# Four graph attention layers on eight cores: heads combined in pairs, column maxima taken in columns, the last graph in halves, and new written-out orders

## The chip, the cores and the metric

One Trainium2 chip, all 8 of its cores, each with its own engines: TensorE (PE, matrix products and transposes), VectorE (DVE), ScalarE (ACT), GpSimd (POOL), and SyncE (SP), which here only issues transfers. The batch of 32 graphs is cut into 4 graphs for each core; weights and the adjacency matrix go to every core. The metric is device microseconds (us) of the slowest core; the median of the runs is compared.

## The reference

```python
def layernorm(x): return (x - mean(x)) / sqrt(var(x) + 1e-5)
def gat(h, f1, f2, mask):                       # one head
    e = leaky_relu(f1[:, None] + f2[None, :], 0.2)
    return softmax(where(mask, e, -inf)) @ h
# x: (32, 512, 256) float32, adj: (512, 512)
# layer 0: out = relu(x @ W1 + b1)  (512 wide); gat without a mask, 1 head; elu, elu, + out
#          out = relu(out @ W2 + b2) (256 wide); gat with adj, 1 head; elu, elu, + out, relu
# layer 1: 8 heads of 32; softmax also weighted by (adj + 1e-6) ** softplus(beta); @ W_out.T
# layer 2: 4 heads of 64, adj mask, elu
# layer 3: 4 heads of 64, adj mask, elu
# after each layer: x = layernorm(x + layer(x))
```

The kernel numbers five attention stages: 0 and 1 (the two of layer 0, "wide", one head), 2 (layer 1, 8 heads), 3 and 4 (layers 2 and 3, 4 heads each).

## The kernel before

Nodes lie in 4 tiles of 128 (NT), features along the free axis. A leaky ReLU under an exponential is the larger of two products of a row and a column factor, so the weights of a head need no exponential of a 512 x 512 matrix.

**Stages 0 and 1.** `spread` (lines 1534 to 1545) turns one score column and then the other into a 128 x 512 matrix in a PSUM bank, four transposes each; DVE's `score` reduces the first to its maximum over 512 columns (line 924). `wide_weights` builds the weights and `wide_out` multiplies by them.

**Stages 2 to 4.** `h` makes the products of a node tile with the weights and with the score columns. `rows` turns all 2H score columns into rows (line 1531), ACT copies them to SBUF (line 1302), SP writes the H rows f1 to DRAM (`fw`, line 748) and reads each back spread over 128 partitions (`f1`, line 756, a ring of 5 buffers). DVE takes the maximum of the rows (line 907), puts it on a diagonal (line 910), and TensorE's `score` spreads it; two subtractions and a bound follow (lines 940, 941, 944). `step` on ACT makes a 0/1 matrix per head, four instructions per head (line 1359); `T` and `N` on DVE mask it (lines 1103, 1096, 1110). `products` (line 1062), `rest1` (line 1070) and `rest2` (line 1077) split the values into three bfloat16 parts. `heads` and `heads_n` on TensorE multiply (line 1611, `head_product`): in stages 3 and 4 a head needs a product with T and one with N, in stage 2 one with T and the shared `all_v` (line 1646). Each job has one of 8 PSUM banks. `combine` on DVE then takes each head on its own: three instructions of 132 elements in stage 2 (lines 1135, 1137, 1143), two of 260 elements in stages 3 and 4 (lines 1140, 1143). `quotient` (lines 1157, 1159) divides by the softmax sums in two halves of two node tiles; `elu` on ACT, `residual3` and `stats` on DVE, `rstd` on POOL (a power, line 821) close the layer, and for the output `shift` on DVE (line 1049), `norm` on ACT (line 1403) and `store_y` on POOL (line 812).

**Setup.** ACT loads the attention vectors as single rows; TensorE multiplies them by a column of ones to spread them over the partitions (`att`, line 1499, six products), and DVE's `score_weights` (lines 851, 854) multiplies the weights by them from PSUM. `mean` (`products`, line 1446) adds the two halves of a weight matrix over the partitions by two matrix products for each of stages 2 to 4.

**Order.** Nothing is scheduled at run time. `SCHEDULE` holds one list of steps for each engine, `graph:step.indices`, for TensorE with the bank behind a slash. An engine takes its steps strictly in that order and waits at each for its semaphores; a bank is taken over when the step that empties its last job has run (`emptied`). The first graphs run their early stages while later graphs load; at the end only graph 3's stages 3 and 4, with those of graphs 1 and 2, are left.

Of the kernel before, what the change touches and what calls it, by code (L numbers as in the profile page):

```python
# [54 lines left out]
        0:fw.2 0:f1.2.3 0:f1.2.1 0:f1.2.2 0:f1.2.0 0:f1.2.7 0:f1.2.4 0:f1.2.5 0:f1.2.6 0:fw.3 0:f1.3.0 0:f1.3.1 0:f1.3.3  # L55
        0:f1.3.2 1:fw.2 1:f1.2.0 1:f1.2.1 1:f1.2.6 1:f1.2.2 1:f1.2.5 1:f1.2.4 1:f1.2.3 0:fw.4 0:f1.4.0 0:f1.4.1 0:f1.4.2
        1:f1.2.7 0:f1.4.3 2:fw.2 2:f1.2.0 2:f1.2.2 2:f1.2.1 2:f1.2.3 2:f1.2.6 1:fw.3 2:f1.2.5 2:f1.2.4 2:f1.2.7 1:f1.3.1
        1:f1.3.2 1:f1.3.3 1:f1.3.0 2:fw.3 2:f1.3.1 2:f1.3.0 2:f1.3.3 2:f1.3.2 3:fw.2 3:f1.2.0 3:f1.2.1 3:f1.2.3 3:f1.2.2
        3:f1.2.7 3:f1.2.6 3:f1.2.4 3:f1.2.5 1:fw.4 1:f1.4.0 1:f1.4.2 1:f1.4.1 1:f1.4.3 3:fw.3 3:f1.3.1 3:f1.3.0 3:f1.3.3
        3:f1.3.2 2:fw.4 2:f1.4.2 2:f1.4.1 2:f1.4.0 2:f1.4.3 3:fw.4 3:f1.4.0 3:f1.4.3 3:f1.4.1 3:f1.4.2""",  # L60
    "tensor": """
        0:mlp1.0/0 0:mlp1.1/1 0:mlp1.2/2 0:bias/3 0:att.0/4 0:att.1/5 0:att.2/6 0:mlp1.3/7 1:mlp1.0/0 1:mlp1.1/1
        0:h.0.0.0/2 0:h.0.1.0/3 0:h.0.2.0/4 0:h.0.3.0/5 0:att.3/7 0:att.4/0 0:att.5/1 1:mlp1.2/2 1:mlp1.3/6 0:h.0.0.1/3
        0:mean.2/4 0:priorT.0/5 0:priorT.1/7 0:priorT.2/2 0:h.0.1.1/6 0:h.0.2.1/0 0:h.0.3.1/3 1:h.0.0.0/4 0:spread.0/15
        1:h.0.1.0/7 1:h.0.2.0/2 0:wide_out.0.0/6 0:den/0 0:wide_out.0.1/3 0:rden/4 1:h.0.3.0/1 0:wide_out.0.2/5
        0:wide_out.0.3/7 1:h.0.0.1/2 0:priorT.3/6 1:h.0.1.1/0 0:mlp2.0/3 0:mlp2.1/4 1:h.0.2.1/1 0:h.1.0/5 0:h.1.1/7
        0:h.1.2/2 0:h.1.3/6 0:res.0/0 0:res.1/3 0:spread.1/41 0:mean.3/5 0:mean.4/7 1:h.0.3.1/2 2:mlp1.0/6 1:spread.0/41
        0:wide_out.1.0/5 0:wide_out.1.1/7 0:wide_out.1.2/2 0:wide_out.1.3/4 1:wide_out.0.0/0 1:wide_out.0.1/1 0:xT.2/35
        1:den/7 0:h.2.0/2 0:h.2.1/4 0:h.2.2/3 0:h.2.3/5 1:rden/7 1:wide_out.0.2/2 0:rows.2/0 1:wide_out.0.3/1
        0:score.2/4 2:mlp1.1/3 2:mlp1.2/5 1:mlp2.0/7 1:mlp2.1/2 2:mlp1.3/0 0:all_v.0/1 0:heads.2.0.0/4 0:heads.2.0.1  # L70
        0:all_v.1/1 0:all_v.2/6 0:heads.2.1.0/3 0:heads.2.1.1 0:heads.2.2.0/5 0:all_v.3/7 0:heads.2.2.1 1:res.0/2
        0:heads.2.3.0/0 0:heads.2.3.1 0:heads.2.4.0/1 0:heads.2.5.0/6 1:h.1.0/4 1:h.1.1/3 0:heads.2.4.1 0:heads.2.5.1
        1:h.1.2/5 0:heads.2.6.0/7 0:heads.2.6.1 1:res.1/0 0:heads.2.7.0/1 0:heads.2.7.1 1:h.1.3/6 2:h.0.0.0/4
        1:spread.1/35 0:oT/71 2:h.0.1.0/6 0:wout.0/4 0:wout.1/3 2:h.0.2.0/5 0:xT.3/71 1:wide_out.1.0/6 0:h.3.0/4
        1:wide_out.1.1/3 1:wide_out.1.2/5 1:wide_out.1.3/7 0:h.3.1/2 0:h.3.2/1 0:h.3.3/6 2:h.0.3.0/4 0:rows.3/0
        1:xT.2/35 2:h.0.0.1/7 0:score.3/2 1:h.2.0/1 1:h.2.1/6 2:h.0.1.1/4 1:h.2.2/0 1:h.2.3/3 2:h.0.2.1/5 2:h.0.3.1/7
        0:heads.3.0.0/2 0:heads_n.3.0.0/1 0:heads_n.3.1.0/6 0:heads_n.3.0.1 0:heads_n.3.1.1 0:heads.3.0.1
        0:heads_n.3.2.0/0 0:heads_n.3.2.1 2:spread.0/43 1:rows.2/5 0:heads_n.3.3.0/7 0:heads_n.3.3.1 0:heads.3.1.0/2
        0:heads.3.1.1 0:heads.3.2.0/1 0:heads.3.3.0/6 0:heads.3.2.1 0:heads.3.3.1 2:wide_out.0.0/0 2:wide_out.0.1/4
        2:den/3 1:score.2/5 0:xT.4/72 3:mlp1.0/1 0:h.4.0/6 0:h.4.1/3 0:h.4.2/5 0:h.4.3/7 3:mlp1.1/2 3:mlp1.2/6  # L80
        0:rows.4/3 2:rden/5 1:all_v.0/7 1:all_v.1/3 0:score.4/0 1:all_v.2/5 1:all_v.3/4 1:heads.2.0.0/7 1:heads.2.1.0/0
        1:heads.2.0.1 1:heads.2.2.0/3 1:heads.2.1.1 1:heads.2.2.1 2:wide_out.0.2/5 2:wide_out.0.3/4 1:heads.2.3.0/7
        1:heads.2.4.0/0 1:heads.2.5.0/3 1:heads.2.3.1 1:heads.2.4.1 1:heads.2.5.1 1:heads.2.6.0/5 1:heads.2.6.1
        2:mlp2.0/4 0:heads.4.0.0/7 0:heads.4.1.0/0 0:heads.4.0.1 0:heads.4.1.1 0:heads.4.2.0/3 0:heads.4.2.1 2:mlp2.1/5
        0:heads.4.3.0/4 0:heads.4.3.1 0:heads_n.4.0.0/5 0:heads_n.4.1.0/1 0:heads_n.4.2.0/2 0:heads_n.4.0.1
        0:heads_n.4.1.1 0:heads_n.4.2.1 2:res.0/6 0:heads_n.4.3.0/5 0:heads_n.4.3.1 2:h.1.0/7 2:res.1/0 1:heads.2.7.0/3
        2:h.1.1/4 1:heads.2.7.1 2:h.1.2/1 2:h.1.3/2 3:mlp1.3/5 2:spread.1/74 3:h.0.0.0/3 3:h.0.1.0/1 1:oT/25 3:h.0.2.0/7
        3:h.0.3.0/4 1:wout.0/3 1:wout.1/1 3:h.0.0.1/2 1:xT.3/57 2:wide_out.1.0/4 2:wide_out.1.1/3 2:wide_out.1.2/1
        2:wide_out.1.3/2 3:h.0.1.1/6 3:h.0.2.1/5 3:h.0.3.1/0 2:xT.2/74 1:h.3.0/3 2:h.2.0/1 2:h.2.1/2 2:h.2.2/6 2:h.2.3/5
        3:spread.0/07 2:rows.2/4 1:h.3.1/3 1:h.3.2/1 1:h.3.3/2 2:score.2/6 1:rows.3/5 3:wide_out.0.0/0 3:wide_out.0.1/7  # L90
# [1617 lines left out]
```

## Time and profile before

| what | value |
|---|---|
| median of 3 runs | 549.94 us (549.45 to 592.16) |
| profiled execution: span of the slowest core (core 0) | 548.3 us |
| spans of the 8 cores | 541.3 to 548.3 us |
| granted TensorE clock, mean of core 0 | 0.966 |
| TensorE matmul busy | 502.1 us (92%) |
| VectorE busy | 418.4 us (76%), 864 instructions |
| ScalarE busy | 373.1 us (68%), 715 instructions |
| GpSimd busy | 29.4 us |
| DMA | 29.67 MB |

The profiled execution is known by its span alone; what lies around it is taken as the 1.6 us between 548.3 and the median. Busy shares are averages over stages whose limits differ, so the tables of stretches are the ones to read. "idle before ... <-releaser" in a row is how long the engine stood still ahead of it and what ended that.

### The profile page before, as it was taken

The page shows a single profiled execution, that of the slowest core. Times are in us where ns is not written, and L with a number is a line of the kernel's source. Part 1 is how long each engine was busy: PE and PEld are TensorE (multiplying, and loading weights), DVE is VectorE, ACT ScalarE, POOL GpSimd, SP SyncE. Part 2 cuts the span into 40 slices and gives each one's busy share as a digit, 9 for nine tenths or more (in the row PEclk, how much of TensorE's full clock was granted, in tenths as well). Part 3 has the DMA queues.
Part 4 walks back from the last instruction along what each step waited for, and adds up shares of the span by engine and source line. Part 5 has one row for each costly group of instructions (what it writes and reads, how often), then busy time and mean ns, then how long its engine had stood idle before and what let it go on. Part 6 is the DMA issues. An engine that isn't in the chain of part 4 may idle for free.

```text
span 548.3 us, 14744 instructions; the slowest of 8 cores (541.3 to 548.3 us)
## 1 busy us (share of the span) xinstructions
PE 502.1 (92%) x6156; PEld 394.0 (72%) x6156; DVE 418.4 (76%) x864; ACT 373.1 (68%) x715; POOL 29.4 (5%) x40
## 2 busy tenths in 40 slices
PE   4999999998999999999999999999998998958770
PEld 2468558663898896677888868669997987958770
DVE  0686434757485788999384498988999989999994
ACT  0462344476947875779637779896978989794644
POOL 1000000000001000100001000010000001001002
PEclk9889999999999999899999999999998999988895
DMA  8911000004201205002002042111004021300202
GB/s 177 294 47 40 1 1 1 0 3 94 99 3 39 78 2 136 1 4 99 2 2 77 0 120 60 60 38 56 27 3 136 22 79 32 109 22 2 80 4 115
DMA packets 17840, 29.67 MB, mean 54 GB/s; under 512 B 4775, under 2 KB 6059, under 8 KB 17774
## 3 DMA queue, kind: packets, MB, share of 16 engines
q1 hardware_dynamic: 15872, 22.42, 14.3%
q0 software_dynamic: 1584, 5.77, 3.5%
q8 instruction: 49, 0.80, 0.6%
q10 hardware_dynamic: 318, 0.54, 0.5%
q14 instruction: 17, 0.14, 0.1%
HBM read 26.49 MB, written 2.23 MB: 52 GB/s over the span
## 4 chain that ended last, share of the span: by engine, by line
PE 60%; DVE 18%; ACT 11%; issue 5%; DMA 4%; POOL 1%; SPq 0%; POOLq 0%; DVEq 0%; ACTq 0%
PE bank L1446 38%; PE bank L1611 10%; ACT tm L1359 8%; PE bank L1646 3%; PE bank L1437 2%; DMA f_rows<-f_dram 2%; PE bank L1667 2%; DVE moments L1036 2%; DVE nm L1110 1%; DVE tm L1096 1%; PE bank L1543 1%; DMA w<-in_L_gnn_mlp_w_dram 1%; PE bank L1499 1%; DVE regionB L1062 1%; DVE regionB L1070 1%
## 5 line engine op out<-in xcount | busy, mean ns | idle before, releaser
L1359 ACT ACTIVATE tm<-f_rows,steep 128x512 bf16<-128x512 f32 (+1 forms) x256 | 160.2, 711 | 21.8 <-DMA f_rows<-f_dram 15.5
L1611 PE MATMUL bank<-regionB,tm 128*128 128x66 bf16 (+1 forms) x1536 | 53.4, 196 | 7.1 <-DVE rec L1157 6.3
L1611 PEld LDWEIGHTS bank<-regionB,tm 128*128 128x128 bf16 (+1 forms) x1536 | 52.4, 98 | 10.4 <-issue 7.9
L1446 PE MATMUL bank<-wx,regionA 128*128 128x256 f32 (+2 forms) x224 | 52.1, 380 | 0.0
L1103 DVE TENSOR_TENSOR tm<-tm,priorT 128x2048 bf16<-128x2048 bf16 x32 | 38.8, 1220 | 14.9 <-ACT tm L1359 14.9
L1446 PEld LDWEIGHTS bank<-wx,regionA 128*128 128x128 f32 x224 | 41.7, 189 | 6.7 <-issue 1.0
L1446 PE MATMUL bank<-regionA 128*128 128x512 f32 x96 | 42.8, 595 | 0.0
L821 POOL TENSOR_TENSOR moments<-moments,minus_half 128x4 f32<-128x4 f32 x16 | 19.8, 1239 | 337.2 <-DVE moments L1042 337.2
L1611 PE MATMUL bank<-regionA,tm 128*128 128x66 bf16 (+1 forms) x768 | 27.1, 195 | 5.2 <-DVE regionA L1070 3.4
L1446 PEld LDWEIGHTS bank<-regionA 128*128 128x128 f32 x96 | 17.7, 190 | 19.2 <-issue 18.9
L1611 PEld LDWEIGHTS bank<-regionA,tm 128*128 128x128 bf16 (+1 forms) x768 | 25.9, 98 | 6.2 <-issue 3.5
L1611 PE MATMUL bank<-regionC,nm 128*128 128x65 bf16 x768 | 26.3, 194 | 0.4 <-issue 0.4
L1611 PEld LDWEIGHTS bank<-regionC,tm 128*128 128x128 fp8e4 x768 | 24.9, 96 | 2.2 <-issue 1.9
L1611 PE MATMUL bank<-regionC,tm 128*128 128x65 bf16 x768 | 26.0, 193 | 0.5 <-DVE regionC L1070 0.5
L1611 PEld LDWEIGHTS bank<-regionC,nm 128*128 128x128 fp8e4 x768 | 25.1, 97 | 1.0 <-issue 0.5
L1446 PE MATMUL bank<-xTA,w 128*128 128x512 f32 x48 | 25.5, 673 | 0.0
L1096 DVE TENSOR_TENSOR tm<-tm,mask 128x512 int32<-128x512 int32 x32 | 21.8, 686 | 4.3 <-ACT tm L1359 4.3
L851 DVE TENSOR_TENSOR regionB<-wx,bank 128x512 f32<-128x512 f32 (+1 forms) x10 | 9.0, 898 | 17.9 <-PE bank L1499 17.6
L1446 PE MATMUL bank<-regionA,w 128*128 128x512 f32 x48 | 22.1, 600 | 0.3 <-DVE regionA L994 0.2
L1110 DVE TENSOR_TENSOR nm<-mask,tm 128x512 int32<-128x512 int32 x32 | 21.6, 685 | 0.5
L1446 PE MATMUL bank<-hvB,regionB 128*128 128x259 f32 x96 | 21.6, 381 | 0.0
L1646 PE MATMUL bank<-regionB,priorT 128*128 128x264 bf16 x144 | 19.4, 287 | 2.0 <-DVE regionB L1070 1.5
(252 smaller groups left out, 1028.7 us busy)
## 6 DMA issues: line engine op xcount, KB each, us to landing
f_rows<-f_dram SPq DMA_DIRECT2D x64, 256.0 KB, 3.8
xTA<-in_xT_dram POOLq DMA_DIRECT2D x3, 512.0 KB, 4.5
xB<-in_x_dram POOLq DMA_DIRECT2D x3, 512.0 KB, 4.3
wx<-in_L_gnn_W_fc_dram SPq DMA_DIRECT2D x2, 512.0 KB, 9.3
tm<-in_adj_dram SPq DMA_DIRECT2D x1, 1024.0 KB, 7.6
out_dram<-tC POOLq DMA_DIRECT2D x2, 512.0 KB, 3.4
w<-in_L_gnn_mlp_w_dram ACTq DMA_DIRECT2D x2, 256.0 KB, 6.7
xTC<-in_xT_dram SPq DMA_DIRECT2D x2, 256.0 KB, 5.5
```

Of the source, the lines that this page charges most:

```text
L821: gp.tensor_tensor(mem.rstd[:, :], mem.ve[:, :], minus_half[:, :], ALU.pow).then_inc(ly.rstd_ready.sem, 1)
L851: dve.tensor_tensor(out.rearrange("p (k n) -> p k n", k=2), x, part_of.unsqueeze(1).broadcast_to([P, 2, N]), ALU.mult).then_inc(scored.sem, 1)
L1036: dve.bn_stats(mem.bn[:, t, :], t_in[:, t, :]).then_inc(done.sem, 1)
L1096: dve.tensor_tensor(x, x, mask8[:, :].bitcast(I32), ALU.bitwise_and).then_inc(L[l].T_ready.sem, 1)
L1103: dve.tensor_tensor(x, x, mask, ALU.min).then_inc(L[l].T_ready.sem, 1)
L1110: dve.tensor_tensor(nm8[nm_slot[r, job]].bitcast(I32), mask8[:, :].bitcast(I32), tm8[tm_slot[r, ("T", l, h)]].bitcast(I32), ALU.bitwise_xo ...
L1359: act.activation(out, f1_rows[f1_slot[r, ("f1", l, h)]][:, :], ACT.Relu, scale=STEEP, bias=at(l, r).steep[:, t, h:h + 1]).then_inc(L[l].st ...
L1437: last = pe.transpose(out[:, n * P:(n + 1) * P], src[:, t, k * P:(k + 1) * P], ident[:, :])
L1446: last = pe.matmul(out[:, 0:n], lhsT(k), rhs(k), start=(k == 0), stop=(k == K - 1))
L1611: last = pe.matmul(out[:, t * n:(t + 1) * n], w[:, j, t * P:(t + 1) * P], x, start=(t == 0 and j == 0 and part == 0), stop=(t == NT - 1 an ...
L1646: last = pe.matmul(out[:, 0:n].rearrange("p (h f) -> p h f", h=8), priorT[:, j, t * P:(t + 1) * P], x[:, :, 1, :], start=(part == 0 and j ...
L1667: last = pe.matmul(out[:, n * D:(n + 1) * D], B_of(r).xT[:, k, t * P:(t + 1) * P], woT[:, k, :], start=(k == 0), stop=(k == KD - 1))
```

## The change

- **Pairs of heads.** `jobs_of` gives the banks of two heads at once (`/34`), `begin_pair` waits until both are empty, and `combine` reads both banks by one access pattern. Each combine instruction covers two heads: 84 `combine` steps for 160. The matrix products are the same ones.
- **Maxima.** Stages 2 to 4: DVE takes the maximum over the 4 node tiles inside each partition, `peak` turns these 128 x H numbers, DVE reduces 128 of them, and `score` is a transpose. Stages 0 and 1: a new step `top` reduces the column the same way, `spread.k.0` is one transpose for four, and the maximum is over 128 columns for 512. f1's weights carry a minus sign, so one subtraction serves both score columns of stages 2 to 4.
- **One instruction for two.** `products` in stages 3 and 4, the reciprocal of `quotient`, and `elu` and `residual3` of stage 4 for graphs 0 to 2 take both halves together. The parts of stages 3 and 4 are laid out by side, so N's side can start before T's.
- **Weights.** The attention vectors come from DRAM already spread over 128 partitions; the six `att` products are gone. `wx_sum` adds two weight halves on DVE (3 instructions), and `mean` is one product for two.
- **Graph 3.** In stages 3 and 4 f1 is spread by TensorE into a bank (`spread1`, four transposes per head, 8 heads) in place of the way through DRAM; in stage 4 the products, the combination, `quotient`, `elu`, `stats`, `rstd` run in two halves of two node tiles; DVE normalises the last two tiles by itself; the output goes out as one transfer of two tiles and two of one tile, from SP and ACT.
- **Other.** The stores move from POOL to SP. `xT` and `oT` are cut by node tiles instead of features. An early copy on ACT sets its table. `mlp1` of graph 0 goes in two parts. A step `warm` is in the code, but no order names it. All five orders are new.

```diff
-SCHEDULE: sync 76 steps, tensor 446, vector 673, scalar 344, gpsimd 28
+SCHEDULE: sync 71 steps, tensor 486, vector 599, scalar 356, gpsimd 25
+        0:mlp1.0.0/0 0:mlp1.1.0/1 0:mlp1.2.0/2 0:mlp1.0.1 0:bias/3 0:mlp1.1.1 0:mlp1.2.1 0:mlp1.3.0/4 0:mlp1.3.1
+        0:h.0.0.0/5 0:h.0.1.0/6 1:mlp1.0/7 0:h.0.2.0/3 1:mlp1.1/0 0:h.0.3.0/1 0:h.0.0.1/2 1:mlp1.2/4 0:h.0.1.1/7
+        0:h.0.2.1/5 0:h.0.3.1/6 1:mlp1.3/3 0:spread.0.0/1 0:spread.0.1/0 1:h.0.0.0/2 1:h.0.1.0/7 0:wide_out.0.0/5
...
+        0:score_weights.0.0 0:score_weights.0.1 0:score_weights.1 0:score_weights.2 0:top.0 0:score.0.0 0:score.0.1
...
+        3:combine.4.1.1.1 3:residual3.4.0.1 3:quotient.4.1 2:shift.4 3:residual3.4.1.0 3:stats.4.0
+        3:residual3.4.1.1 3:stats.4.1 3:shift.4 3:norm.4""",
...
+            sp.dma_start(att_rows[:, 1024:1536], a_hand.rearrange("n o -> (n o)").partition_broadcast(P)).then_inc(wx_loaded[1], 16)
...
                 def rows(r, l, part):
                     if part == 0:
-                        dve.wait_ge(ly.rows_out.sem, ly.rows_out.upto(r, 1))
-                        ins = dve.tensor_reduce(mem.mx[0:2 * H, :], at(l, r).fr, AX.X, ALU.max)
+                        dve.wait_ge(ly.h_ready.sem, ly.h_ready.upto(r, 4))
+                        _, f2 = score_columns(l, r)
+                        ins = dve.tensor_reduce(mem.top[:, 0:H], f2.rearrange("p t h -> p h t"), AX.X, ALU.max)
                     else:
-                        ins = dve.tensor_scalar(mem.dg[0:2 * H, 0:H], ident[0:2 * H, H:2 * H], mem.mx[0:2 * H, 0:1],
-                                                None, ALU.mult)
+                        dve.wait_ge(*is_ready(("peak", l), r))
+                        ins = dve.tensor_reduce(mem.mx[0:H, :], bank(("peak", l), r)[0:H, 0:P], AX.X, ALU.max)
...
-                        dve.tensor_tensor(mem.u2[:, :, 0:H], f2, M, ALU.subtract).then_inc(done.sem, 1)
-                        dve.tensor_tensor(mem.z[:, :, 0:H], f1, M, ALU.add).then_inc(done.sem, 1)
+                        dve.tensor_tensor(mem.zu[:, :, :, :], both, M, ALU.subtract).then_inc(done.sem, 1)
...
-                def combine(r, l, h, part):
+                def combine(r, l, pair_of, part, half=None):
+                    q = st.q[:, :, ts, 0:W]
+                    num = st.vh[:, ts, h * W:(h + 2) * W].rearrange("p t (b f) -> p b t f", b=2)
+                    def side(name, a, n):
+                        b0, b1 = (bank_of[r, (name, l, h + x, *at_half)] for x in range(2))
+                        return psum[:, b0:b1 + 1:b1 - b0, 0:nt * n * W].rearrange(
+                            "p b (t a f) -> p b t a f", t=nt, a=n)[:, :, :, a, :]
...
+                def norm(r, l):
+                    for t in (2, 3):
+                        dve.tensor_scalar(t_io[:, t, :], t_io[:, t, :], mem.mv[:, t, 0:1], mem.rstd[:, t:t + 1],
+                                          ALU.subtract, ALU.mult).then_inc(L[l].norm_steps.sem, 1)
...
-                def att(r, i):
...
-                    products(("mean", l), r, KD, lambda k: ones[:, :], lambda k: wx[l][:, k, :], D + 2 * HEADS[l])
+                    products(("mean", l), r, 1, lambda k: ones[:, :], lambda k: wx_sum(l), D + 2 * HEADS[l])
...
+                def begin_pair(job, r):
+                    name, l, h, *half = job
+                    begin((name, l, h + 1, *half), r)
+                    return begin(job, r)
```

## Rows read from the trace of the kernel before

**Rows 1.** Stretches: bounds, length, busy PE, PEld, DVE, ACT, POOL (us), clock, DMA, GB/s
```profile
13.70:41.00 27.30, 27.30 (x83) 15.26 (x82) 21.77 (x28) 15.45 (x23) 0.78 (x1) 0.87 0.61 171
51.00:340.00 289.00, 284.70 (x2758) 215.46 (x2757) 199.27 (x407) 195.49 (x384) 11.57 (x12) 0.99 0.14 39
340.00:400.00 60.00, 58.91 (x816) 47.06 (x813) 55.12 (x113) 50.39 (x95) 2.69 (x2) 1.00 0.13 41
400.00:470.00 70.00, 64.69 (x1154) 57.19 (x1152) 66.98 (x155) 60.91 (x122) 4.39 (x4) 0.98 0.21 63
470.00:532.60 62.60, 49.73 (x1298) 47.60 (x1294) 60.97 (x128) 41.83 (x78) 2.93 (x2) 0.92 0.12 37
```

**Rows 2.** Chain that ended last: start, us, what
```profile
16.56 2.68 PE bank L1499 x6
33.19 2.13 PE bank L1499 x6
50.98 0.87 PE bank L1543 x8
...
120.07 1.46 DMA f_dram<-rows
```

**Rows 3.** Timeline of the setup: start, us, engine, line, operation
```profile
14.34 10.61 SPq L735 DMA_DIRECT2D wx<-in_L_gnn_W_dram  x4
...
42.23 1.08 PE L1446 MATMUL bank<-wx,ones 128*128 128x272 f32 x4
```

**Rows 4.** DMA issues of the first 60 us: size of one, us to landing
```profile
wx<-in_L_gnn_W_dram SPq DMA_DIRECT2D x4, 128.0 KB, 8.1
```

**Rows 5.** Timeline of DVE, one head's combination in stage 2, and the next one's start
```profile
340.11 0.28 DVE L1135 TENSOR_TENSOR qB<-hvB,bank 128x132 f32<-128x132 f32 x1
340.43 0.29 DVE L1137 TENSOR_TENSOR qB<-qB,z 128x132 f32<-128x132 f32 x1
340.76 0.29 DVE L1143 TENSOR_TENSOR hvB<-bank,qB 128x132 f32<-128x132 f32 x1
340.97 0.28 DVE L1135 TENSOR_TENSOR qB<-hvB,bank 128x132 f32<-128x132 f32 x1
```

**Rows 6.** Timeline of DVE, combinations in stage 4
```profile
518.66 0.42 DVE L1143 TENSOR_TENSOR hvB<-bank,qB 128x260 f32<-128x260 f32 x1
519.00 0.42 DVE L1140 TENSOR_TENSOR qB<-bank,z 128x260 f32<-128x260 f32 x1
```

**Rows 7.** Timeline of DVE, maximum and diagonal of stage 4, graph 3
```profile
508.10 0.67 DVE L907 TENSOR_REDUCE mx<-rows 8x1 f32<-8x512 f32 x1
508.81 0.22 DVE L910 TENSOR_SCALAR dg<-ident,mx 8x4 f32<-8x4 f32 x1
508.95 0.42 DVE L1140 TENSOR_TENSOR qB<-bank,z 128x260 f32<-128x260 f32 x1
```

**Rows 8.** DVE in 340 to 532.6, line by line: L907, L1135, L1143, L1157
```profile
340.00:532.60 192.60, 4.04 (x6) 0.96 0.16 48
340.00:532.60 192.60, 3.98 (x14) 0.96 0.16 48
340.00:532.60 192.60, 13.96 (x38) 0.96 0.16 48
340.00:532.60 192.60, 2.98 (x14) 0.96 0.16 48
```

**Rows 9.** Timeline of the end
```profile
533.41 0.43 DVE L1143 TENSOR_TENSOR w<-bank,zbA 128x260 f32<-128x260 f32 x1
534.83 0.63 ACT L1341 ACTIVATE w<-hpA 128x512 f32<-128x512 f32 x1 [1.69 <-DVE hpA L1159]
540.19 1.00 POOL L821 TENSOR_TENSOR moments<-moments,minus_half 128x4 f32<-128x4 f32 x1 [4.50 <-DVE moments L1042]
541.43 2.07 ACT L1403 ACTIVATE w<-w,moments 128x256 f32<-128x256 f32 x4 [1.14 <-DVE moments L1049]
544.04 0.75 POOL L812 DMA_DIRECT2D out_dram<-w  x1 [2.10 <-issue]
```

More of the change, by code:

```diff
@@ L238 @@
+        3:rstd.4.0 3:rstd.4.1""",
 }
@@ L279, in kind_of @@
     name, *at = job
-    if name in ("bias", "att", "mean", "priorT"):
+    if name == "peak":
+        return ("M", at[0])
+    if name in ("warm", "bias", "mean", "priorT"):
         return ("setup",)
@@ L358, in sb @@
             return ctx.enter_context(nc.sbuf_tensor(name, shape, dt))
-        banks = [ctx.enter_context(nc.psum_tensor(f"bank{b}", [P, 512], F32)) for b in range(BANKS)]
+        psum = ctx.enter_context(nc.psum_tensor("banks", [P, BANKS, 512], F32))
+        banks = [psum[:, b, :] for b in range(BANKS)]
         def bank(job, g):
@@ new lines, in mean, with xT, mlp1 @@
+                    products(("mean", l), r, 1, lambda k: ones[:, :], lambda k: wx_sum(l), D + 2 * HEADS[l])
+                def xT(r, l, q):
+                    pe.wait_ge(L[l - 1].t_ready.sem, L[l - 1].t_ready.upto(r, q + 1))
+                    transposes(("xT", l, q), r, stage_at(l - 1, r).t, [(t, k) for k in range(KD) for t in (2 * q, 2 * q + 1)])
+                def mlp1(r, c, only=None):
+                    job = ("mlp1", c)
+                    out = bank(job, r) if only == 1 else begin(job, r)
+                    if c == 0 and r:
+                        pe.wait_ge(*x_loaded.through(r))
+                    for k in range(KD) if only is None else (only,):
+                        if r == 0:
@@ L1485, in bias, with warm @@
+                    if only != 0:
+                        end(job, last)
+                def warm(r):
+                    out = begin(("warm",), r)
+                    for n in range(24):
+                        last = pe.transpose(out[:, n % 4 * P:(n % 4 + 1) * P], ident[:, :], ident[:, :])
+                    end(("warm",), last)
                 def bias(r):
                     out = begin(("bias",), r)
-                    pe.wait_ge(first_rows_loaded, 16 * 3)
+                    pe.wait_ge(first_rows_loaded, 16 * 2)
@@ L1547, in score, with spread1 @@
+                def spread1(r, l, h):
+                    N, x, out = WIDTH[l], values(l, r), begin(("spread1", l, h), r)
+                    pe.wait_ge(L[l].h_ready.sem, L[l].h_ready.upto(r, 4))
+                    for t in range(NT):
+                        last = pe.transpose(out[:, t * P:(t + 1) * P], x[:, t, N + h:N + h + 1].broadcast_to([P, P]), ident[:, :])
+                    end(("spread1", l, h), last)
                 def score(r, l):
@@ L1669, in wout @@
                     end(("wout", q), last)
-                return {"bias": bias, "mean": mean, "att": att, "spread": spread, "priorT": priorT_out, "xT": xT, "mlp1": mlp1, "h": h, "rows": rows, "score": score, "den": den, "rden": rden,
+                return {"warm": warm, "bias": bias, "mean": mean, "spread": spread, "spread1": spread1, "peak": peak, "priorT": priorT_out, "xT": xT, "mlp1": mlp1, "h": h, "rows": rows, "score": score, "den": den, "rden": rden,
                         "wide_out": wide_out, "mlp2": mlp2, "res": res, "heads": heads, "heads_n": heads_n, "all_v": all_v,
```

877 lines of the change are left out of this document (484 added, 393 removed).

## The prediction

> **What bounds the kernel now.** I first read the page's share by slices and then the table of stretches [rows 1], looking in each row for the engine that leaves least of its length free. From 51 to 340 us TensorE works 284.7 of 289.0 us while VectorE and ScalarE are busy for 199 and 195: TensorE's amount of work is the time there. From 340 on VectorE is full: 55.1 of 60, 67.0 of 70, 61.0 of 62.6. TensorE is still nearly full up to 470 (58.9 of 60, 64.7 of 70) and only then falls to 49.7 of 62.6. After the last product at 532.6 comes a tail of one instruction after the other [rows 9]. So there are three places, each with its own currency: TensorE time in front, VectorE time behind (with TensorE right below it), latency at the end. The chain of waits names the parts of the first that the change touches [rows 2], the timelines what one step costs on VectorE [rows 5 to 7].
>
> **Front, in TensorE time.** The six `att` products go: 2.68 + 2.13 = 4.8 us [rows 2]. Around them the granted clock averages 0.87 over 27.3 us [rows 1], which is 3.5 us lost between the levels of 1.2 and 2.4 GHz; the one-row products of `bias` ahead of them stay, so I take half, 1.8, and keep 0 and 3.5 as ends. `mean`: four records in 1.08 us [rows 3] become two, three times: 1.6. `spread`: eight transposes in 0.87 us [rows 2] are 0.109 each; three go in each of 8 stages, 7 of them in front: 2.3. Six of the twelve `peak` transposes lie in front: minus 0.7. `wx_sum` costs VectorE three short instructions that lie beside a third of free VectorE time. Sum 9.8, ends 8.0 and 11.5. The latencies of graph 0 do not shrink with it: its row still goes through DRAM (1.46 us for the write alone, rows 2), and 4.3 us of TensorE idle stand there already [rows 1]. A front with less other work covers such waits worse, so I take three quarters, 7.4; lower end 2.
>
> **Back, in VectorE time from 340 on.** What an instruction costs in a full queue is its distance to the next start, not its duration.
> Maxima: 508.10 to 508.95 is 0.85 us [rows 7]. In its place stand a reduction of 16 numbers and one of 128 from PSUM. The nearest row, an instruction of 132 elements, takes 0.21 to the next independent start [rows 5]; with 0.1 for the small one and a wait I take 0.35. That saves 0.5, six times [rows 8]: 3.0 (ends 2.2 and 3.6).
> Combination, stage 2: a head takes 340.11 to 340.97 = 0.86 us [rows 5], a pair 1.72. From 132 to 260 elements the duration grows from 0.29 to 0.42 [rows 5, 6], 1.0 ns an element, so three instructions of 264 take 0.86 + 3 x 0.13 = 1.25. Saved 0.47 for each of 7 pairs (14 heads, rows 8): 3.3.
> Combination, stages 3 and 4: 0.34 from start to start [rows 6], four are 1.36; two of 520 elements are 2 x (0.34 + 0.26) = 1.20. Of the 38 last instructions [rows 8], 14 are stage 2's and 4 are the heads that graph 3 now does in halves; 20 heads are 10 pairs at 0.16: 1.6. Reading across two banks could be slower than one; no row has it, I take no loss.
> Reciprocals: 14 at 0.21 [rows 8], 6 go: 1.3. `products` loses 14 instructions, the score subtraction 7, `residual3` 4; the start cost in rows 6 is 0.34 - 0.26 = 0.08, so 25 of them give 2.0.
> Sum 11.2, ends 7 and 15. Cover: before 470 TensorE's free time is only 1.1 + 5.3 = 6.4 us [rows 1], and two thirds of the 11.2 (7.5) fall there. TensorE becomes the limit before all is cashed: I take 5 there and 3.7 behind, 8.7. The 32 `spread1` transposes add 3.5 us to TensorE, in a stretch where it has 12.9 free; they take the DRAM way out of graph 3's last two stages. VectorE is what these wait for, so I count nothing for it. The stores and `f1` leave SP and POOL freer; neither queue sets a time now.
>
> One rule bears on this sum. The Trainium skill, "VectorE: DVE Perf Modes", section "The DRAIN you can't avoid", says that the next instruction cannot start before the pipe of the last has emptied. By it every removed instruction would give back its whole fixed part, here 0.42 - 0.26 = 0.16, and terms of 1.6 and 2.0 would be 3.2 and 4.0, 3.6 us more. The trace does not agree for independent neighbours: 0.42 long, 0.34 apart [rows 6]. The sum goes by the trace.
>
> **End.** From the last combination (533.41) to 548.3 are 14.9 us [rows 9]. To the power on POOL at 540.19 go 6.8, mostly four tiles through VectorE; with half of them left behind the last products, that is about 4.4. `shift`, four tiles on ScalarE and the issue, 541.19 to 544.79, are 3.6; two VectorE instructions of one tile (0.42 is the nearest, an instruction of 260 elements, rows 6) and an issue of about 0.5 make 1.3. The landing took 3.5; a smaller transfer may take down to the 1.46 of rows 2 or just as long. Graph 3's stage 4 has about 0.5 us of added small instructions. I take 2.4 + 2.3 - 0.5 = 4.2, ends 2 and 6.5.
>
> **Sum.** 7.4 + 8.7 + 4.2 = 20.3 off the profiled span of 548.3 gives 528.0; the median stands 1.6 above the span, so 529.6: I say 530.
>
> **Rivals.**
> *All of it is cashed*, and the orders, which are new throughout, also take out waits: 11.5 + 15 + 6.5 = 33 off, 517. For it: TensorE idles 10.7 us between 51 and 470 that an order can remove. Against: before 470 two engines are within 6 us of full.
> *The score weights come late.* SP needed 10.61 us to issue four loads [rows 3], which landed after 8.1 [rows 4]. Now the spread vectors, 2688 x 4 x 128 bytes = 1.38 MB, are added, 8 us at the 171 GB/s of rows 1, and `top.0` stands behind `score_weights.2` in VectorE's order. Stage 2's weights were in at about 14.3 + 5.3 + 8.1 = 27.7; with up to 8 more and some 3 of VectorE work that is 39. TensorE asks for `spread.0` at about 41: 51.0 [rows 2] less 2.7 and 2.1 of `att` and two graph 1 steps that now come later. The margin is 2 us; each us past it costs one. Five late: 535.
> *The orders give it back.* The instructions go, but each engine's list is new, a fixed list turns any misjudged length into a wait, and `combine` waits for the second head. Gains of 20 shrink to 1 to 7: 543 to 549. Against: a third of the saving is work taken off an engine that is full whatever the order.
> *Pairs starve TensorE of banks (slower).* `begin_pair` needs two empty banks, and the first head's bank is held until the second is multiplied and the pair combined. There are 48 pair slots, 12 a graph. If TensorE waits through one pair's combination, 1.25 us, at a slot, it loses that in front of 470, where it has no slack. Sixteen such slots eat the 20; all 32 before 470 cost 40 and give 530 + 40 = 570. Against: the orders alternate pairs over other banks, and a pair in stage 2 keeps TensorE busy far longer than its 1.25 us.
> That the change does not do what it says I give no chance apart: the steps left out are countable, and a step without effect falls under the third.
>
> **Chances.** Forecast (522 to 537) 0.50; all cashed 0.15; late weights 0.10; given back 0.18; starved 0.07. Over 2% faster, about what a measurement of this kernel tells from no change, is under 539: forecast, all cashed and most of the third, 0.74. Within 2%: 0.20. Over 2% slower (above 561): 0.06, nearly all of the last. The range from 515 to 546 leaves out the last rival, half of the given back and the far end of the second, about 0.2.
>
> **What would show it.** No products at `att`; matmuls right behind `bias` at 0.43 us a record, not 0.85; `spread.0` about 10 us earlier. TensorE's busy time about 6 less in all. VectorE's busy time near 400, with pairs at 264 elements near 0.42 and 520 elements near 0.69. In the stretches, TensorE full until some 330 and VectorE after. The last combination less than 11 us before the end. It is wrong if TensorE idles in front on a bank that a `combine` holds, if VectorE waits at `score_weights`, or if the tail shows ScalarE or POOL between the last product and the store as long as now.

## The result, and the profile after

**Time.** The kernel after takes 518.49 us (median of 4 runs, 517.25 to 522.81), beside 549.7 us for the kernel before on the same chip. The ratio is 0.946, with an interval of 0.941 to 0.950: 5.4% faster, about 30 us. A second measurement, on the chip of the last experiments, gave the same ratio (0.946, 0.944 to 0.949) with 518.16 us. The forecast was 530 us and its range 515 to 546. The time lies in the range, 12 us below the forecast, and on the number of the rival in which all is cashed (517). In some executions a die is disturbed and the time some per cent longer; they are left out of all ratios, and where few others remain, these are named one by one.

The profiled execution took 517.25 us, its span is 515.4 us (548.3 before). First the page, its busy times:

```profile
span 515.4 us, 14558 instructions; the slowest of 8 cores (506.5 to 515.4 us)
PE 487.1 (95%) x6138; PEld 385.9 (75%) x6138; DVE 396.4 (77%) x759; ACT 366.1 (71%) x706; POOL 27.4 (5%) x37
```

TensorE was busy for 502.1 us before and VectorE for 418.4. So 15 of the 32.9 us of span are TensorE's own work. The rest is free time between its first and its last product (what busy time, start and end leave of the span), which fell from 23.6 to 10.4 us (minus 13.2), an end that is 3.8 shorter, and a start that is 0.9 shorter. Of the 13.2 us of free time, 9.7 lie behind 470 us. About half of the 15 us of work is the clock. In slices of 10 us, busy time multiplied by the missing share of the granted clock makes some 11 us in the kernel before (3.4 ahead of 41 us, 1.7 at 220, 5.8 behind 400) and 3.6 in the kernel after; this is an estimate. Here are the stretches of the kernel after, with the columns of [rows 1]:

```profile
13.70:41.00 27.30, 27.30 (x109) 19.73 (x108) 18.45 (x28) 9.91 (x22) 1.49 (x2) 1.00 0.75 190
51.00:340.00 289.00, 283.98 (x2902) 214.41 (x2901) 200.31 (x385) 204.56 (x399) 9.16 (x9) 0.99 0.15 40
340.00:400.00 60.00, 59.85 (x896) 50.63 (x895) 57.59 (x116) 53.17 (x106) 6.16 (x6) 1.00 0.20 59
400.00:470.00 70.00, 67.94 (x1468) 62.25 (x1465) 68.40 (x121) 62.45 (x121) 2.92 (x2) 1.00 0.15 45
```

Three things stand in them, each against its row in [rows 1]. The granted clock of the first stretch was 0.87 and is 1.00. From 340 to 470 us TensorE was free for 1.1 + 5.3 us and is now free for 0.15 + 2.06. VectorE is free for 2.4 + 1.6 us there: two engines are full together. The front, 51 to 340, is as full as it was.

The second place to look is TensorE's timeline at the start (start, busy, line, shape, count):

```profile
8.72 2.64 PE L1633 MATMUL banks<-xTC,w 128*128 128x512 f32 x5
11.29 1.49 PE L1651 MATMUL banks<-ones,rows 1*128 1x1 f32 x12
12.71 3.70 PE L1633 MATMUL banks<-xTC,w 128*128 128x512 f32 x8
```

Eight records behind `bias` take 3.70 us, 0.46 each at the granted clock of 1.00. `spread.0` starts at 36.99; it was 50.98 before [rows 2].

Third, the combinations on VectorE (by form: count, busy us, mean ns):

```profile
L1264 DVE TENSOR_TENSOR zbA<-w,banks 128x264 f32<-128x264 f32 x4 | 1.7, 428 | 0.1
L1269 DVE TENSOR_TENSOR qB<-banks,zu 128x520 f32<-128x520 f32 x4 | 2.8, 688 | 0.0
```

The two durations are those the prediction gave (0.42 and 0.69). So the size of an instruction over two banks was foreseen well. What such a saving is worth is another matter, below.

### The profile page after: what moved, and what is told of

Its sections match the earlier page's. It is cut to its first block and busy times, and to the rows that moved or that the text cites. A ratio compares the mean times of both kernels' runs of the same rounds, so it can differ in the third digit from the quotient of the medians.

```text
span 515.4 us, 14558 instructions; the slowest of 8 cores (506.5 to 515.4 us)
## 1 busy us (share of the span) xinstructions
PE 487.1 (95%) x6138; PEld 385.9 (75%) x6138; DVE 396.4 (77%) x759; ACT 366.1 (71%) x706; POOL 27.4 (5%) x37
## 5 line engine op out<-in xcount | busy, mean ns | idle before, releaser
L1784 PEld LDWEIGHTS banks<-regionB,tm 128*128 128x128 bf16 (+1 forms) x1536 | 53.2, 98 | 5.4 <-DVE tm L1223 2.5
L1784 PE MATMUL banks<-regionB,tm 128*128 128x66 bf16 (+1 forms) x1536 | 54.8, 195 | 2.1 <-DVE tm L1223 1.3
L1598 PE MATMUL banks<-wx,regionA 128*128 128x256 f32 (+2 forms) x224 | 51.2, 382 | 0.0
L1598 PEld LDWEIGHTS banks<-wx,regionA 128*128 128x128 f32 x224 | 41.6, 189 | 6.8 <-issue 1.0
L1598 PE MATMUL banks<-regionA 128*128 128x512 f32 x96 | 43.0, 597 | 0.0
L1598 PEld LDWEIGHTS banks<-regionA 128*128 128x128 f32 x96 | 17.8, 190 | 19.3 <-issue 19.1
L1784 PEld LDWEIGHTS banks<-regionC,tm 128*128 128x128 fp8e4 x768 | 26.6, 97 | 1.9 <-issue 1.1
L1784 PE MATMUL banks<-regionC,tm 128*128 128x65 bf16 x768 | 27.5, 193 | 0.0
L1784 PE MATMUL banks<-regionC,nm 128*128 128x65 bf16 x768 | 26.8, 193 | 0.6 <-DVE nm L1234 0.5
L1784 PEld LDWEIGHTS banks<-regionC,nm 128*128 128x128 fp8e4 x768 | 25.4, 97 | 2.1 <-DVE nm L1234 1.1
L1784 PE MATMUL banks<-regionA,tm 128*128 128x66 bf16 (+1 forms) x768 | 26.0, 193 | 0.5 <-DVE tm L1223 0.4
```

Source lines behind the costliest of these rows:

```text
L1598: last = pe.matmul(out[:, 0:n], lhsT(k), rhs(k), start=(k == 0), stop=(k == K - 1))
L1784: last = pe.matmul(out[:, at_t * n:(at_t + 1) * n], w[:, j, t * P:(t + 1) * P], x, start=(at_t == 0 and j == 0 and part == 0), stop=(t == ...
```

## The experiments

The plan was to put each part of the old work back into the new kernel alone, then all of it, and so get a price for each part and for the orders. Theory A is the prediction's account; the rivals stand in the expectations. Every kernel but one is the kernel after with the edit shown.

**All but f1 put back.** Combination per head, maxima over 512 columns, two subtractions, cut instructions, `mean` by two products, six one-row products in `bias`, and the end as a whole, with the new orders.

> The changed kernel with its new orders, but with the work put back: each combine instruction cut into one for each head, maxima over 512 columns by four transposes, two score subtractions, the products, reciprocals, elu and residual of one instruction cut in two, mean by two products, six one-row products in front, the last graph normalised on ScalarE and stored as one transfer. Changed kernel 518.5, before 549.7. Theory A, the removed work was worth more than my sum: 541 to 548, nearly all of the 31 us come back. Theory B, the new orders by themselves took out waits: 528 to 538, at least 12 us of the gain stay. The trace should show TensorE's idle time between its first and last product near 10 us for B, near 20 for A.

541.88 and 540.36 us. So some 22.6 of the 31 us come back and about 8 stay. The time is at the edge of theory A, but the free time of TensorE between its first and last product is 13.4 us, nearer to theory B's 10. What stays must be the orders, or what was not put back: above all the way of `f1` through `spread1`, and the halves of graph 3's last stage.

**The pairs.** Each combination is two instructions of one head instead of one of two:

```diff
-                        ins = dve.tensor_tensor(q, side("N", 0, 1), rr, ALU.mult)
+                    for b in range(2):
+                        q = st.q[:, b, ts, 0:W]
...
+                        elif part == 0:
+                            ins = dve.tensor_tensor(q, side("N", 0, 1), rr, ALU.mult)
```

> The changed kernel with each of the 84 combine instructions cut into one for each head, at the same place; banks and orders stay paired. 84 start costs of 0.08 us are 6.7 us of VectorE time over the kernel, about 3.9 us of it in the last 200 us. My sum (distance from start to start): 521 to 523, 3 to 5 over the changed kernel. By the skill's rule that each instruction pays its whole fixed part (0.16): 526 to 530. Theory B (waits, not instructions, make the gain): 519 to 521.

520.14 us (518.88 to 521.92): plus 1.65 for all the combination instructions doubled, in four graphs. The runs do not tell this from nothing (ratio 0.950, 0.943 to 0.957). The prediction had 4.9 for those behind 340 us alone. VectorE's busy time is 5.3 us more (401.7 for 396.4), 0.06 for each of the 84 added instructions, where 0.08 was expected. So the work was there and hardly showed in the time. The stretches:

```profile
340.00:400.00 60.00, 59.08 (x856) 49.32 (x855) 57.38 (x121) 52.60 (x105) 6.16 (x6) 1.00 0.19 59
400.00:470.00 70.00, 68.36 (x1478) 62.58 (x1474) 69.55 (x141) 62.59 (x121) 2.92 (x2) 1.00 0.14 45
```

TensorE is busy for 127.4 of these 130 us, as in the kernel after (127.8), and VectorE for 126.9 (126.0). The added VectorE work takes free time of VectorE beside a TensorE that is just as full.

**Six products in front.** First with one row, as `att` had them, then the same count over 128 rows:

```diff
                     pe.wait_ge(first_rows_loaded, 16 * 2)
+                    for n in range(6):
+                        pe.matmul(out[:, :], ones[0:1, :], bias_rows[0][:, :], start=True, stop=True)
```
```diff
                     pe.wait_ge(first_rows_loaded, 16 * 2)
+                    for n in range(6):
+                        pe.matmul(out[:, :], ones[:, :], A_of(0).xT[:, 0, :], start=True, stop=True)
```

> The changed kernel with six products of one row by 512 columns put back into the bias step. Their own time is 5.0 us (twelve records in the kernel before). Theory A, the clock that fell around them was the larger part of the front's gain: 9 to 11 us, 528 to 530, with the granted clock from 13.7 to 41 us near 0.87 again and matmul records of 0.85 us behind them. Rival: only their own time, 523 to 524, clock near 1.00.

> The same six products at the same place with all 128 rows in place of one. Own time 12 records at 0.43 us, 5.2 us. If the clock explains what e3 costs beyond its own time, this one costs 4 to 6 us (523 to 525) and the granted clock from 13.7 to 41 us stays at 1.00; if it is only that the chain of graph 0 starts later, both cost the same.

With one row: 530.81 and 528.5, 11 us more than the kernel after. With 128 rows: 524.99, 524.68 and 523.74, 6 us more. With one row the granted clock from 10 to 24 us is 0.61 to 0.77 on all eight cores; with 128 rows, as in the kernel after, it is 1.00 on all of them. First the row of that stretch on core 6 (0.67), whose mean clock over the whole span is 0.979, then the timelines of TensorE, with one row on the same core and with 128 rows:

```profile
10.00:24.00 14.00, 14.00 (x30) 7.17 (x29) 9.93 (x9) 0.86 (x2) 0.00 (x0) 0.67 0.91 293
```

```profile
12.28 8.08 PE L1650 MATMUL banks<-rows,ones 1*128 1x512 f32 x12
20.16 2.55 PE L1653 MATMUL banks<-ones,rows 1*128 1x1 f32 x12
22.64 6.60 PE L1633 MATMUL banks<-xTC,w 128*128 128x512 f32 x8
```
```profile
11.17 5.31 PE L1650 MATMUL banks<-xTC,ones 128*128 128x512 f32 x12
16.41 1.49 PE L1653 MATMUL banks<-ones,rows 1*128 1x1 f32 x12
17.84 3.70 PE L1633 MATMUL banks<-xTC,w 128*128 128x512 f32 x8
```

Two lessons. 5.31 us of full-speed work put into the front cost 6 us: TensorE time in front counts whole, not at three quarters. And the same six products with one row cost 5 us more, since they and what follows them, `bias` (2.55 for 1.49) and the products behind it (6.60 for 3.70), run in part or wholly at the lower of the two levels: the granted clock of core 6 is 0.67 from 10 to 24 us and 0.53 from 20.3 to 29.

**The old kernel without `att`.** The only one that starts from the kernel before: no `att` products, the vectors loaded broadcast as in the kernel after.

```diff
-        0:mlp1.0/0 0:mlp1.1/1 0:mlp1.2/2 0:bias/3 0:att.0/4 0:att.1/5 0:att.2/6 0:mlp1.3/7 1:mlp1.0/0 1:mlp1.1/1
+        0:mlp1.0/0 0:mlp1.1/1 0:mlp1.2/2 0:bias/3 0:mlp1.3/7 1:mlp1.0/0 1:mlp1.1/1
...
-                    a, out = bank(job, r)[:, 0:512], prod[l][:, 0:2 * N]
+                    a, out = att_rows[:, at_a + part * n:at_a + (part + 1) * n], prod[l][:, 0:2 * N]
```

> The kernel before, in its own order, with one part of the change alone: the six att products are gone and the attention vectors come from DRAM broadcast to all partitions, as in the kernel after. Theory A (the att products cost their own 4.8 us and also hold the clock down, and both come back): the granted clock of 13.7 to 41 us rises from 0.87 to about 1.0 and the time falls by 9 to 11 us, 539 to 541. Theory B (the prediction's terms, own time and half of the clock, three quarters of it cashed): 544 to 546. Theory C (the fixed order was cut for the old lengths, so VectorE's weights or the larger transfers are now what TensorE waits for): 547 to 552, with new idle time of TensorE in front of spread.0.

543.61 us (541.85 to 545.67), ratio 0.992 (0.989 to 0.995): minus 4.6. The first stretch, and what TensorE waited for from 8 to 60 us (us in total, times, longest):

```profile
13.70:41.00 27.30, 24.15 (x103) 16.68 (x103) 23.53 (x33) 16.15 (x25) 1.49 (x2) 1.00 0.83 216
PE bank L1453 <- DVE wx L868: 2.7, 1, 2.7
```

The clock does rise to 1.00 on this core (0.90 to 1.00 over the eight) and the loss of [rows 1] is gone, but 3.15 us of the gain turn into free time of TensorE: `mean` waits 2.7 us for VectorE's score weights, and the chain of waits leads from there to the landing of `a_dst`, 6.92 us of transfer, behind two issues of 4.7 us each on SyncE. That is the rival of the late score weights, seen in the old order. In the kernel after VectorE has stage 2's weights ready at 35.05 us and `top` at 35.89, one microsecond ahead of `spread.0`. So it cost nothing there, but only just.

**The maxima.** Four transposes of `peak` and reductions over 512 columns, and two subtractions:

```diff
-                        ins = dve.tensor_reduce(mem.mx[0:H, :], bank(("peak", l), r)[0:H, 0:P], AX.X, ALU.max)
+                        ins = dve.tensor_reduce(mem.mx[0:H, :], bank(("peak", l), r)[0:H, :], AX.X, ALU.max)
```

> The kernel after with the maxima put back in all stages: four transposes of peak and reductions over 512 columns where one and 128 stand, and the scores by two subtractions. Theory A (the price of the work: VectorE 0.5 us for each maximum and about 0.25 for each second subtraction, in the six places behind 340 us, 3 to 4.5, and some of the same in front where TensorE's rows and the mlp weights are the limit): plus 3 to 6, 521.5 to 524.5. Theory B (each stage waits for its own chain peak to score, so all 16 count whatever the place, 0.75 each plus TensorE's transposes): plus 8 to 12, 526.5 to 530.5. Theory C (hidden beside the other graph's work): under 2.

523.12 us (522.25 to 523.81): plus 4.6 over 518.5. VectorE is busy for 404.2 us, 7.8 more, TensorE for 491.7, 4.6 more. The prediction's terms for this part are 3.0 behind and 2.3 - 0.7 in front, 4.6 as well. But this is not quite the old work: the old kernel takes these maxima from the rows and has no `peak`, and 36 of the 60 added transposes are `peak`'s. So the number bears out the size and not each term.

**`f1` through DRAM.** Graph 3's stages 3 and 4 again take `rows`, the store `fw` and the broadcast loads `f1`, in place of 32 `spread1` transposes:

```diff
 def f1_in_psum(l, g):
-    return l in (3, 4) and g == len(PLACE[0]) - 1
+    return False
```

> The kernel after with graph 3's stages 3 and 4 taking f1 through DRAM again (rows, store, broadcast load) in place of the 32 spread1 transposes; the other orders stay. Theory A (a latency of some 3 to 6 us stood in the last two stages, and spread1 took it out): plus 3 to 6 us, 521.5 to 524.5. Theory B (as the prediction put it, VectorE is what these stages wait for and the way of f1 counts for nothing): 517.5 to 519.5. Theory C (the transposes cost TensorE 5.4 us and the DRAM way is the better one now): 513 to 516.

527.23 us, plus 8.7; ratio 0.962 (0.956 to 0.968). This is more than any theory had, and it is the step that the prediction counted at nothing. The chain of waits of this kernel around stage 3 and around stage 4 (start, us, what):

```profile
446.69 0.60 ACT rows L1435
...
447.31 1.37 DMA f_dram<-rows
...
448.69 3.12 DMA f_rows<-f_dram
...
486.99 0.59 ACT rows L1435
...
487.60 1.38 DMA f_dram<-rows
...
488.99 3.37 DMA f_rows<-f_dram
```

Each time a copy, a write and a read stand one behind the other, about 5 us, twice. Until 430 us the two kernels run alike. Then TensorE waits as its waits from 400 to 515 us show, first of this kernel, then of the kernel after:

```profile
PE banks L1784 <- DVE hvC L1272: 5.4, 1, 5.4
PE banks L1784 <- DVE tm L1216: 3.9, 2, 3.0
```
```profile
PE banks L1691 <- DVE top L997: 1.7, 1, 1.7
PE banks L1589 <- DVE hpA L1292: 1.4, 2, 0.9
```

The names of the releasers are VectorE's in all four. But the row of ScalarE ahead of the first two, and the stretch, read

```profile
451.97 6.23 ACT L1501 ACTIVATE tm<-f_rows,steep 128x512 uint8<-128x512 f32 x10 [4.37 <-DMA f_rows<-f_dram]
...
400.00:470.00 70.00, 62.52 (x1258) 56.85 (x1257) 63.46 (x111) 57.60 (x112) 2.92 (x2) 0.95 0.18 58
```

VectorE itself is busy for only 63.5 of the 70 us from 400 to 470, where the kernel after has 68.4. A transfer delays ScalarE's step, this delays VectorE's mask, and this TensorE. TensorE's free time between its first and last product is 20.4 us, 10 more than in the kernel after. And the waits cost twice: its busy time is nearly the same (486.5 for 487.1) though the transposes of `spread1`, 5.4 us, are gone and only 1.2 us of `rows` is added, because behind the waits the granted clock is lower. From 430 to 500 us it is 0.91 on this core, 0.98 on the slowest core of the kernel after; over the eight cores 0.88 to 0.93, and 0.96 to 1.00. By the estimate in slices of 10 us this is about 3.5 us of work more.

**Everything put back.** The first experiment and the one with `f1` through DRAM together.

> The kernel after's orders with every part of the work that was tried alone put back together: combine instructions cut per head, the maxima over 512 columns, the cut halves, mean by two products, six one-row products, the end as a whole, and now graph 3's f1 through DRAM too. Theory A (the new orders by themselves give nothing, and what the earlier run with everything but f1 put back had kept, 541, was nearly all the spread1 transposes): 547 to 551, no change from before. Theory B (the orders themselves took waits out): 538 to 543. Theory C (f1's way matters only where VectorE is quick, so it hides behind the heavier VectorE work): 541 to 544.

548.35 us (546.22 to 550.28), ratio 1.002 (1.000 to 1.004). It takes as long as the kernel before. From 541 to 548.35 is 7.2 us, the price of `f1`'s way beside the heavier VectorE work; TensorE's free time between its first and last product goes from 13.4 to 20.6 us with it. But this is not the old work in new orders. Its six one-row products stand in one block and take 8.14 us, where `att` took 2.68 + 2.13 [rows 2], and `peak` has 48 transposes that the old kernel has not. TensorE is busy for 509.4 us, 7.3 more than before, VectorE for 411.6, 6.8 less, while TensorE's free time is 3.0 less than before (20.6 for 23.6) and the end 2.3 shorter. So the new orders, with graph 3's last stage in halves (it stays), give something that the heavier TensorE work takes; how much the orders give by themselves is not shown.

**The end.** Four tiles normalised on ScalarE and one store:

```diff
-                    for t in range(2 if in_halves(l, r) else NT):
+                    for t in range(NT):
-                    store_tile(act, r, t)
+                    return
```

> The kernel after with the last graph's end put back: four tiles normalised on ScalarE and one store of the whole. Theory A (the end's gain is the shorter chain and the smaller stores, by the prediction 2.3 us): plus 2 to 2.5, 520.5 to 521. Theory B (the transfer lasts as long whatever its size, so only the ScalarE steps count): plus 1 to 1.5. Theory C (three stores and two queues cost as much as they give): no change, 518 to 519.

517.62 us (515.75 to 517.85), ratio 0.944 (0.941 to 0.948): no difference. In its profile the last combination starts at 502.79 and the span ends at 513.9, 11.1 us; in the kernel after these are 505.30 and 515.4, 10.1 us. So the three small stores and the two VectorE tiles save 1.0 us in place, which the whole does not show. The rest of the shorter end (14.9 us in [rows 9]) is left to the halves, which were not tried alone.

**The cut instructions.** `products`, `reciprocal`, `elu` and `residual3` of stages 3 and 4 in two again:

```diff
-                        dve.reciprocal(rec, every[:, :, :, F]).then_inc(done.sem, 1)
+                        dve.reciprocal(rec[:, 0:2], every[:, 0:2, :, F])
+                        dve.reciprocal(rec[:, 2:4], every[:, 2:4, :, F]).then_inc(done.sem, 1)
```

> The kernel after with products, reciprocal, elu and residual3 of stages 3 and 4 cut in two again. Theory A (each removed start is worth what the prediction took, 1.3 for the reciprocals and 2.0 for the starts): plus 3, 521 to 522. Theory B (as with the pairs cut apart, which cost 1.6 for 4.9 predicted, only a third shows because TensorE is nearly as full): plus 1, 519 to 520. Theory C (the cut instructions cost their whole fixed part of 0.16 us and stand in the stages' own chains): plus 5 or more.

518.12 us in a single run, beside 517.67 (the median of five of the kernel after on the same chip, 516.7 to 518.97). This speaks against the 3 us of the prediction and for a cost under a microsecond or none, as far as one run can.

**The kernel after again.**

> The kernel after, unchanged, on the same chip as the three below, to have them beside it: 517 to 520. It also says how the single parts of the earlier runs are to be read, which were set against 518.5.

518.16 us, ratio 0.946 (0.944 to 0.949).

**A try at a faster kernel.** The stretch of graph 3's stage 4 in which VectorE alone is waited for, 482.5 to 489.4 us, with one of its six long instructions on POOL:

```diff
-        3:products.4.0 3:products.4.1 3:rest1.4.0 3:rest1.4.1 3:rest2.4.0 3:rest2.4.1 3:T.4.0 3:T.4.1 2:combine.4.1.0
+        3:products.4.0 3:rest1.4.0 3:rest2.4.0 3:rest1.4.1 3:rest2.4.1 3:T.4.0 3:T.4.1 2:combine.4.1.0
...
-        2:rstd.1 3:load_res 2:rstd.2 0:rstd.4 3:ones 3:rstd.1 1:rstd.3 2:rstd.3 3:rstd.2 3:rstd.3 1:rstd.4 2:rstd.4
+        2:rstd.1 3:load_res 2:rstd.2 0:rstd.4 3:ones 3:rstd.1 1:rstd.3 2:rstd.3 3:rstd.2 3:rstd.3 3:products.4.1 1:rstd.4 2:rstd.4
```

> A try at a faster kernel: after, with one of the two products of graph 3's stage 4 (1.21 us on VectorE, 482.5 to 484.8 in the trace of after, in a stretch of 6.9 us where VectorE alone is waited for) on POOL, which is free from 477.8 to 497.9, and rest2 of the first half ahead of rest1 of the second. Theory A (the stage waits for VectorE's six instructions there): minus 0.8 to 1.2, 517.3. Theory B (POOL takes longer than the 3.6 us that VectorE is busy meanwhile, and the wait moves to it): plus 0 to 3. Theory C (no change, as the heads wait for step.4 on ScalarE anyway): within 0.5.

Ratio 0.949 (0.945 to 0.952), beside 0.946 (0.944 to 0.949) for the kernel after on the same chip: nothing gained. The timeline shows why, VectorE's instruction and POOL's:

```profile
485.07 1.92 POOL L908 TENSOR_TENSOR regionA<-wx,regionA 128x1024 f32<-128x1024 f32 x1 [4.52 <-ACT regionA L1466]
485.21 1.81 DVE L1050 TENSOR_SCALAR zu<-zu 128x16 f32<-128x16 f32 x1
486.94 1.21 DVE L1188 TENSOR_TENSOR regionA<-wx,regionA 128x1024 f32<-128x1024 f32 x1
```

An instruction of 16 elements, 0.14 us in the kernel after, takes 1.81 us here and ends with POOL's. VectorE got nothing done while POOL worked, and the 1.2 us taken off it came back as a wait.

## Why the prediction was right, and where not

The time lies inside the range, but by terms that missed both ways: the front and above all `f1`'s way were counted too low, VectorE's terms behind too high.

Put back alone, the parts cost 11 (one-row products), 8.7 (`f1`), 4.6 (maxima), 1.65 (pairs), under 1 (cut instructions) and nothing (end): 26. All together cost 30.2. The 4 to 5 us between are `mean`, which was not tried alone, and what the parts do to each other. These are prices in the new kernel, not shares of the way from the old one: the block of one-row products costs 11 where taking `att` out of the old kernel gave 4.6, and the maxima hold transposes that the old kernel has not.

**Front, `att`'s own time (4.8): right in size, wrong in the discount.** 5.02 us of `att` are gone from TensorE. The step that failed is "I take three quarters": 5.31 us of full-rank products cost 6 (runs 523.74 to 524.99, beside 517.25 to 522.81). No latency of graph 0 came out from under them.

**Front, the clock (1.8, ends 0 and 3.5): mis-sized, by a wrong reason.** I kept half of the loss for the one-row products of `bias`, which stay. They alone do not hold the clock down: it is 1.00 around them. The whole 3.5 us of [rows 1] went, and the pair of kernels with six products shows 5 us between one row and 128. The old order could not cash it, though, since the weights came late (minus 4.6 in all). The prediction had that rival, and its margin of 2 us was in truth 1.

**Front, `spread.0` about 10 us earlier:** 14.0. Of this 5.0 are `att` and 3.5 the clock; the rest is other work that the new order puts behind it (109 records ahead of it for 146).

**TensorE's busy time "about 6 less":** 15.0 less, about half of it the clock. The prediction had a term for the clock in front alone; the estimate above puts about as much again behind 400 us, where the kernel before waited more (5.8 us lost for 2.0).

**Back, the maxima (3.0, with 1.6 in front): right in size.** 4.6 measured, for work that differs by the transposes of `peak`; that the two numbers are the same is luck.

**Back, combination (3.3 + 1.6) and reciprocals and starts (1.3 + 2.0): the durations right, the worth wrong.** They were 8.2 us of VectorE time, and 1.65 and under 1 came back, both near what the runs can tell from nothing. I had reckoned that TensorE would cap the gain before 470, and took 8.7 of 11.2. Put back into the kernel after, where TensorE leaves 2.2 of those 130 us and VectorE 4.0, less than a third of such work shows. What it was worth in the old kernel, where TensorE left 6.4, no run shows.

The Trainium skill, "VectorE: DVE Perf Modes", section "The DRAIN you can't avoid", would have made the terms of the pairs and the starts 3.2 and 4.0. The measured 1.65 and under 1 lie below even the 1.6 and 2.0 that I took from the distance of starts. Since TensorE covers part of it, these runs price the change and not the instruction. VectorE's busy time comes closer to that: 0.06 us for each instruction added, less than the 0.08 of the sum and far from 0.16.

**`spread1` ("I count nothing for it"): the step that failed most.** The reason given was that VectorE is what these two stages wait for. For the kernel before this holds, and not only by the table, where VectorE was busy 61.0 of 62.6 us [rows 1]: from 400 us on its chain that ended last has no transfer in it up to the store of the output, and of TensorE's waits from 340 us on the two longest end with VectorE:

```profile
PE bank L1611 <- DVE rec L1157: 6.3, 1, 6.3
PE bank L1611 <- DVE regionA L1070: 3.4, 1, 3.4
```

What failed is to carry this over to new orders. In them the way through DRAM stands in the chain twice, and it costs 8.7 us with the lighter VectorE work and 7.2 with the heavier. So it is not the lighter work that brings it out. These orders were written for `spread1`, and they seem to leave too little to do beside the transfers; that this is the reason is argued, since the old orders with `spread1` were not run. The clock behind the waits is part of the price, and had no term either.

**The end (4.2, ends 2 and 6.5): right in size.** 14.9 us became 10.1, minus 4.8. But the 2.3 of it that I gave to ScalarE, `shift` and the stores is 1.0 in place, and the earlier part is larger for it: 3.8 for 2.4.

**The rivals.** "All of it is cashed" named the time and not the way. Its VectorE term was 15 us, of which these runs show at most 7. It did say that waits would go: 13.2 us of TensorE's free time went. But it looked for them between 51 and 470 us, where 10.7 became 7.2, and most went behind 470. "The orders give it back" fell: the gain is there with them. "Pairs starve TensorE of banks" fell: TensorE is free for 2.2 us in all from 340 to 470, its longest wait from 400 to 515 us, 1.7, is for `top`, and none of its listed waits in the whole execution (0.2 us and more) ends with a `combine`. "The score weights come late" was near, and real in the old order.

**What stays open.** The new orders with `f1` through DRAM and the old orders with `spread1` are two different things, and only the first was run. So `spread1` and the new orders are priced together only, and how much of the 8.7 us the old order had hidden is not known. Nor are the halves and `mean` priced alone.

## What to carry to other kernels

A chain of waits read from the old kernel holds for the old order of steps. Where a change brings new orders, follow one stage's chain from its input to its first product, add up what lies on it that is nobody's work (here a copy, a write and a read, 5 us), and ask what the new order leaves to do beside it, before pricing the instructions. A wait that comes out into the open cost more than its length here, since TensorE's clock was lower behind it. Where two engines were both near full (TensorE 98%, VectorE 97% from 340 to 470), work put on one alone showed at a third or less; where TensorE alone was full, it showed whole. And the products over one row cost more than their time: the clock of what followed was lower.

## What the runs showed of the hardware

- Six one-row products of 512 columns ahead of `bias`: granted clock 0.67 from 10 to 24 us, 8.08 us for twelve records (core 6); the same over 128 rows: 1.00 and 5.31 us. In the kernel before, the clock is 1.00 during each of the two groups of `att` and 0.75 and 0.69 behind them (19.3 to 26, 35.5 to 41 us). The twelve one-row records of `bias` by themselves, one column each, left it at 1.00.
- An instruction of VectorE that reads two banks of PSUM takes 0.69 us for 520 elements, and 0.42 for 260 from one. With the 1.0 ns an element between 132 and 260 elements that makes 0.68 for 520, so reading over two banks costs nothing that shows.
- A POOL instruction of 1024 elements (1.92 us) held a VectorE instruction of 16 elements for 1.81 us. The Trainium skill, "SBUF — State Buffer", section "SBUF: two separate sides", says that VectorE and GpSimd share one pair of ports as an exclusive lock: a VectorE instruction in a 2-port mode, or one with two inputs in SBUF, and a GpSimd instruction keep each other out, and the second waits for the whole of the first. The trace agrees, if this VectorE instruction (one input, SBUF to SBUF) ran in such a mode, which it does not show: 485.21 + 1.81 is 487.02, POOL's end is 486.99.
- The end with 512 KB in three stores from two queues and two tiles normalised on VectorE: 518.49 us; with one store of the whole and ScalarE alone: 517.62. From the last combination to the end these are 10.1 and 11.1 us.
- With `f1` through DRAM TensorE waits three times, 9.3 us in all, where the kernel after does not, and its granted clock from 430 to 500 us is 0.88 to 0.93 over the cores, for 0.96 to 1.00.
